# Second graph-attention layer: target rows rebuilt per edge from gathered sums, sums scattered into the nodes' products, messages' edge terms accumulated by TensorE

## The diff under test

The table of the sums is now `d_y` of each layer itself, with one column more (the place) and spare rows at its end, which are cleared in the preparation; nothing else is cleared. The scattered sums contain the target's own product, which the gather stage works out by edge, stores in `e_y`, and the scatter stage loads and adds. The aggregation loads one table and adds nothing. Layer 0's gather stage also stores the targets' normed rows in `e_h`. While the aggregation of layer 0 (8 steps of edges) and the second node stage (17 steps) run, GpSimd gathers the sums of the edges' targets from `d_y` and stores them by edge in `e_yd`. Layer 1 uses the same gather stage as layer 0: it gathers the sources' rows only, and works the targets' rows out from `e_yd`, the batch norm's coefficients and `e_h`. The edge terms' product with `wmsg` leaves the gather stage of layer 1: the features are stored as `f_t`, and in the message stage TensorE accumulates their product in the bank that the messages' other product uses.

```diff
-    d_y = dram("d_y", [N, D])
+    d_y = [dram(f"d_y{layer}", [N + SPARE, AGG]) for layer in range(2)]
...
+    f_t = dram("f_t", [D, ESTEP, K * P])
+    e_h = dram("e_h", [E, D])
+    e_y = dram("e_y", [E, D])
+    e_yd = dram("e_yd", [E, AGG])
     z_t = dram("z_t", [D, ESTEP, K * P])
...
+                sp.wait_ge(s_zero.sem, s_zero.at(1))
+                for layer in range(2):
+                    sp.dma_start(d_y[layer][N:N + SPARE, :].rearrange("(p t) d -> p (t d)", p=P), zero[:, :])\
+                        .then_inc(s_spare.sem, 16)
+                sp.wait_ge(s_spare.sem, s_spare.at(32))
 
...
+    def gathered_sums(name, lo, hi):
...
+        def pool_(pool):
+            ring = room["ring"]
+
+            def store(j):
+                r = j % R
+                pool.wait_ge(s_g[r].sem, s_g[r].at(16 * K * (j // R + 1)))
+                pool.nop(nofuse=True)
+                pool.dma_start(e_yd.rearrange("(p t) d -> p t d", t=ET)[:, (lo + j) * K:(lo + j + 1) * K, :], ring[:, r])\
+                    .then_inc(s_st[r].sem, 16)
+
+            for j in range(n):
+                r = j % R
+                if j >= R:
+                    pool.wait_ge(s_st[r].sem, s_st[r].at(16 * (j // R)))
+                for k in range(K):
+                    t = (lo + j) * K + k
+                    pool.indirect_dma_start(out=ring[:, r, k, :], out_offset=None, in_=d_y[0],
+                                            in_offset=GATHER(ap=dst_idx[:, t:t + 1], axis=0)).then_inc(s_g[r].sem, 16)
+                if j:
+                    store(j - 1)
+            store(n - 1)
...
                         stored(dve, t, 1)
-                        dve.tensor_copy(buf_out(1, t), ps[:, :, 2 * H:ROW]).then_inc(s_ev.sem, 1)
+                        dve.tensor_copy(buf_out(1, t)[:, :, 1:AGG], ps[:, :, 2 * H:ROW]).then_inc(s_ev.sem, 1)
...
-            if kind == "first":
-                @block.gpsimd
-                def _(pool):
-
-                    table = t_agg.rearrange("(p t) d -> p (t d)", t=(N + SPARE) // P)
-                    w = 2 * CLEAR * AGG
-
-                    def clear(c):
-                        pool.dma_start(table[:, c * w:(c + 1) * w].rearrange("p (a w) -> p a w", a=2),
-                                       blank[:, :, :]).then_inc(s_clear.sem, 16)
-
-                    woven.pool(pool, clear)
-                    pool.wait_ge(s_clear.sem, s_clear.at(16 * 8))
...
-                    in_two(sp, held[:, bass.ds(t.s * K, K), :], rows(d_y, t.s), s_y[t.c % 4])
-                    in_two(sp, c[:, t.c % 4, :, 0:AGG], rows(t_agg, t.s), s_c[t.c % 4])
+                        if store_pos:
+                            sp.wait_ge(s_at.sem, s_at.at(t.s - 3))
+                            sp.nop(nofuse=True)
+                    in_two(sp, c[:, t.c % 4, :, 0:AGG], rows(table, t.s), s_c[t.c % 4])
...
-                def add(t):
-                    dve.wait_ge(s_y[t.c % 4].sem, s_y[t.c % 4].at(32 * (t.turn(4) + 1)))
-                    dve.wait_ge(s_c[t.c % 4].sem, s_c[t.c % 4].at(32 * (t.turn(4) + 1)))
-                    if pos is not None:
-                        dve.tensor_copy(pos[:, bass.ds(t.s * K, K)], c[:, t.c % 4, :, 0])
-                    dve.tensor_tensor(c[:, t.c % 4, :, 1:AGG], c[:, t.c % 4, :, 1:AGG], held[:, bass.ds(t.s * K, K), :],
-                                      ALU.add).then_inc(s_h.sem, 1)
-
-                pipeline(dve, NSTEP, [(0, add)], 4)
-
-            if beside is not None:
-                @block.gpsimd
-                def _(pool):
-                    beside.pool(pool)
+                def place_of(t):
+                    loaded(dve, t)
+                    dve.tensor_copy(pos[:, bass.ds(t.s * K, K)], c[:, t.c % 4, :, 0]).then_inc(s_at.sem, 1)
+
+                if store_pos:
+                    pipeline(dve, NSTEP, [(0, place_of)], 4)
...
+                    loaded(act, t)
...
+                    loaded(pe, t)
...
-    def gather_both(outer, name, table, e, e_self):
...
-                    gather_step(pool, s, [(src_idx, table, xs[:, b], ROW, s_g[0][b]),
-                                          (dst_idx, table, xd[:, b], ROW, s_g[1][b])])
...
-                    dve.tensor_tensor(zr[:, b], xs[:, b, :, 0:D],
-                                      xd[:, b, :, 0:D], ALU.subtract)
-                    dve.tensor_tensor(e[:, :, at], xs[:, b, :, D:D + H].rearrange("p k h -> p h k"),
-                                      xd[:, b, :, D + H:ROW].rearrange("p k h -> p h k"), ALU.add)
-                    dve.tensor_tensor(e_self[:, :, at], xd[:, b, :, D:D + H].rearrange("p k h -> p h k"),
-                                      xd[:, b, :, D + H:ROW].rearrange("p k h -> p h k"),
-                                      ALU.add).then_inc(s_used.sem, 1)
...
+                def fetch_own(t):
+                    r = t.c % 4
+                    if t.after(4):
+                        sp.wait_ge(s_h.sem, s_h.at(t.s - 3))
+                        sp.nop(nofuse=True)
+                    in_two(sp, yd[:, r], by_step(e_yd, t.s), s_ld[r])
+                    in_two(sp, hr[:, r], by_step(e_h, t.s), s_ld[r])
+
+                def store_own(t):
+                    sp.wait_ge(s_h.sem, s_h.at(t.s + 1))
+                    sp.nop(nofuse=True)
+                    in_two(sp, by_step(e_h, t.s), hd[:, t.b], s_ho[t.b])
 
                 def store(t):
+                    sp.wait_ge(s_po.sem, s_po.at(t.s + 1))
+                    sp.nop(nofuse=True)
+                    in_two(sp, by_step(e_y, t.s), po[:, t.b, :, 2 * H:ROW], s_yo[t.b])
                     sp.wait_ge(s_z.sem, s_z.at(t.s + 1))
                     sp.nop(nofuse=True)
                     sp.dma_start(z_t[:, bass.ds(t.s, 1), :], zk[:, t.b, :]).then_inc(s_zo[t.b].sem, 16)
 
-                pipeline(sp, ESTEP, [(0, mlp.fetch), (5, store)], 4)
+                if layer == 0:
+                    pipeline(sp, ESTEP, [(0, edge.fetch), (2, store_own), (5, store)], 4)
+                else:
+                    pipeline(sp, ESTEP, [(0, edge.fetch), (0, fetch_own), (3, edge.store), (5, store)], 4)
...
+                def second_rows(t):
...
+                    c = Chain(dve, s_dve, 2, t.s)
+                    dve.wait_ge(s_ld[r].sem, s_ld[r].at(64 * (t.turn(4) + 1)))
+                    y = yd[:, r, :, 1:AGG]
+                    c.link(dve.tensor_tensor(y, y, wide_of(bn_s), ALU.mult))
+                    c.link(dve.tensor_tensor(y, y, wide_of(bn_t), ALU.add))
+                    if t.after(2):
+                        dve.wait_ge(s_td.sem, s_td.at(t.s - 1))
+                    dve.scalar_tensor_tensor(hd[:, t.b], y, 0.0, hr[:, r], ALU.max, ALU.add).then_inc(s_h.sem, 1)
...
                 def take(t):
                     at = bass.ds(t.s * K, K)
-                    now = lg[:, t.b]
+                    now = po[:, t.b]
                     dve.wait_ge(s_mm.sem, s_mm.at(t.s + 1))
-                    c = Chain(dve, s_lg, 1, t.s)
-                    c.link(dve.tensor_copy(now, pO[:, :, :]))
-                    dve.wait_ge(s_g[t.c % R].sem, s_g[t.c % R].at(16 * K * (t.turn(R) + 1)))
-                    dve.tensor_tensor(e_self[:, :, at], now[:, :, 0:H].rearrange("p k h -> p h k"),
-                                      now[:, :, H:2 * H].rearrange("p k h -> p h k"), ALU.add)
-                    dve.tensor_tensor(e[:, :, at], xs[:, t.c % R, :, D:D + H].rearrange("p k h -> p h k"),
-                                      now[:, :, H:2 * H].rearrange("p k h -> p h k"), ALU.add).then_inc(s_used.sem, 1)
+                    if t.after(2):
+                        dve.wait_ge(s_yo[t.b].sem, s_yo[t.b].at(32 * t.q))
+                    dve.tensor_copy(now.rearrange("p (a k) c -> p a k c", a=2),
+                                    pO[:, :, 0:HALF * ROW].rearrange("p a (k c) -> p a k c", k=HALF)).then_inc(s_po.sem, 1)
                     dve.wait_ge(s_ts.sem, s_ts.at(t.s + 1))
                     dve.wait_ge(s_hT.sem, s_hT.at(t.s + 1))
                     if t.after(2):
@@ -1510,9 +1501,19 @@
                     dve.tensor_tensor(zk[:, t.b, :].rearrange("d (a n) -> d a n", a=2), pT[:, 1, :, 0:HALF * P],
                                       hdT[:, t.c % 4, :].rearrange("d (a n) -> d a n", a=2),
                                       ALU.subtract).then_inc(s_z.sem, 1)
-
-                pipeline(dve, ESTEP, [(1, scale), (5, take), (0, stats)], 4)
-                mlp.coefficients(dve)
+                    dve.wait_ge(s_po.sem, s_po.at(t.s + 1))
+                    dve.wait_ge(s_g[t.c % R].sem, s_g[t.c % R].at(16 * K * (t.turn(R) + 1)))
+                    dve.tensor_tensor(e_self[:, :, at], now[:, :, 0:H].rearrange("p k h -> p h k"),
+                                      now[:, :, H:2 * H].rearrange("p k h -> p h k"), ALU.add)
+                    dve.tensor_tensor(e[:, :, at], xs[:, t.c % R, :, D:D + H].rearrange("p k h -> p h k"),
```

(169 more changed lines are left out.)

248 lines of the change are left out of this document (90 added, 158 removed).

## The computation

```
# block 0, twice
h = (x @ W).reshape(N, H, D)
e = leaky_relu(alpha_src[src] + alpha_dst[dst], 0.2)      # alpha = <h, a>, per head
alpha = segment_softmax(e, dst)
out = segment_sum(h[src] * alpha, dst).mean(heads) + b
x = relu(batch_norm_over_nodes(out)) + x_res
# block 3
edge_feat = mlp(edge_attr, W_edge)                        # relu, then norm over all edges
message = mlp(concat(x[row], x[col], edge_feat), W_msg)
x = x + segment_sum(message, col) + mlp(x, W_node)
```

## Baseline

| what | value |
|---|---|
| median of 3 runs | 6521.05 us (6518.26 to 6524.36) |
| profiled execution, its own time | 6509.61 us |
| its span | 6507.9 us |
| granted TensorE clock, mean | 0.614 of full speed |
| busy, share of the span | PE 49%, weight loads 41%, VectorE 57%, ScalarE 32%, GpSimd 58% |
| device memory | 529.77 MB read, 442.13 MB written, 149 GB/s over the span |

### Its profile

One profiled execution on the slowest core, in us unless ns is written; L12 is line 12 of the kernel. 1 busy time (PEld: TensorE's weight loads), 2 busy tenths in 40 slices (PEclk: granted clock), 3 DMA queues, 4 the chain that ended last, 5 costly groups with the idle time before them and its releaser, 6 DMA issues. The chain is left out here.

```text
span 6507.9 us, 71374 instructions
## 1 busy us (share of the span) xinstructions
PE 3161.2 (49%) x15368; PEld 2668.3 (41%) x15368; DVE 3683.1 (57%) x10416; ACT 2056.5 (32%) x4727; POOL 3779.5 (58%) x2837
## 2 busy tenths in 40 slices
PE   4666656565333364756423440255565665434300
PEld 4554423465222232756323340255565665434300
DVE  5432366275000364289556768875657876676754
ACT  4554311121111111256345560462224555301000
POOL 6846557102777377661288842448856813388687
PEclk8655577687555576555555555556767787756555
DMA  7942222987222223989799980555547867857632
GB/s 188 256 132 54 53 60 57 198 221 207 69 67 67 54 64 72 204 202 252 197 214 240 250 207 7 113 135 134 142 133 199 234 208 224 234 137 196 162 78 69
DMA packets 896029, 974.62 MB, mean 150 GB/s; under 512 B 602117, under 2 KB 688854, under 8 KB 894175
## 3 DMA queue, kind: packets, MB, share of 16 engines
q1 hardware_dynamic: 708664, 793.75, 47.0%
q0 software_dynamic: 187136, 178.49, 12.6%
HBM read 529.77 MB, written 442.13 MB: 149 GB/s over the span
## 5 line engine op out<-in xcount | busy, mean ns | idle before, releaser
L1207 POOL DMA_INDIRECT t_agg<-edges_sums,out_idx x400 | 475.5, 1189 | 284.5 <-DVE edges_sums L1651 163.2
L1814 POOL DMA_INDIRECT totals<-t_c,now_idx x400 | 524.1, 1310 | 192.5 <-issue 145.8
L1200 POOL DMA_INDIRECT edges_xs<-t_x,src_idx x200 | 239.5, 1197 | 472.1 <-POOLq L616 411.2
L1736 PE MATMUL edges_pY<-edges_w,edges_zc 96*125 96x384 f32 x800 | 392.9, 661 | 225.9 <-DVE edges_msg L1672 187.9
L1854 POOL DMA_INDIRECT own_xs<-t_g,src_idx x200 | 254.9, 1275 | 302.0 <-POOLq L671 241.1
L1736 PEld LDWEIGHTS edges_pY<-edges_w,edges_zc 96*125 96x125 f32 x800 | 198.8, 256 | 418.0 <-DVE edges_msg L1672 220.9
L1200 POOL DMA_INDIRECT edges_xs<-t_h,src_idx x200 | 239.7, 1198 | 196.0 <-POOLq L547 71.1
L1390 DVE TENSOR_TENSOR edges_zr<-edges_xs,edges_xd 125x768 f32<-125x768 f32 x25 | 23.9, 958 | 573.1 <-DMA edges_xd<-t_x,dst_idx 550.3
L403 POOL DMA_INDIRECT place<-t_pos,src_idx x200 | 269.0, 1345 | 124.9 <-issue 84.5
L1672 DVE SCALAR_TENSOR_TENSOR edges_msg<-edges_pY,edges_al,edges_msg 125x96 f32<-125x96 f32 x1200 | 296.3, 309 | 79.6 <-ACT edges_msg L1720 78.8
L2426 POOL DMA_INDIRECT out_dram<-out_x,fin_idx x201 | 271.4, 1350 | 97.8 <-issue 97.2
(11 more groups left out here) (529 smaller groups left out, 10602.1 us busy)
## 6 DMA issues: line engine op xcount, KB each, us to landing
t_g<-third_out SPq DMA_DIRECT2D x50, 700.0 KB
agg_c<-t_agg SPq DMA_DIRECT2D x100, 339.5 KB
held<-d_y SPq DMA_DIRECT2D x100, 336.0 KB
fourth_in<-t_g SPq DMA_DIRECT2D x100, 336.0 KB
t_agg<-first_blank POOLq DMA_DIRECT2D x8, 2462.9 KB, 19.3
z_t<-edges_zk SPq DMA_DIRECT2D x50, 375.0 KB
edges_zc<-z_t SPq DMA_DIRECT2D x50, 375.0 KB
t_h<-first_h SPq DMA_DIRECT2D x50, 364.0 KB
```

Source lines behind the costliest of these rows:

```text
L1200: pool.indirect_dma_start(out=ring[:, k, 0:w], out_offset=None, in_=table, in_offset=GATHER(ap=idx[:, s * K + k:s * K + k + 1], axis=0))\
L1207: pool.indirect_dma_start(out=t_agg, out_offset=GATHER(ap=out_idx[:, s * K + k:s * K + k + 1], axis=0), in_=sums[:, k, :], in_offset=None) ...
L1736: last = pe.matmul(pY[:, k, 0:H * D], zc[:, t.c % 4, k * P:(k + 1) * P], w[:, :], start=True, stop=True)
L1814: pool.indirect_dma_start(out=rows_[:, t, :], out_offset=None, in_=table, in_offset=GATHER(ap=now_idx[:, t:t + 1], axis=0)).then_inc(s_g[r ...
```

## Timing with the edit

Change in run time: -4.7%.

The changed kernel takes 6214.17 us (median of 4 runs, 6210.21 to 6219.9) where the kernel before took 6522.7 us (4 runs): a ratio of 0.9528, 95% interval 0.9512 to 0.9545, or 308.5 us less. The profiled execution has a span of 6217.9 us, 290.0 us less than the one before.

What follows compares the result with a forecast made beforehand. The prediction took most stages to be set by transfers or by GpSimd's issue of indirect transfers. Its terms, 240 + 48 - 35 + 45 + 45 + 65 - 15 = 393 us gained, gave 6128 us, range 6030 to 6230.

Steps and rivals of the forecast that it cites:

- GpSimd's issue sets the gather stage: Layer 1's gather: dropping 200 of 400 GpSimd gathers leaves about 380 us, a gain of 240 us.
- The longer chain through VectorE, TensorE and ScalarE: New gather stage: slower only if this paces it at 24 us a step and contention doubles second node stage; 6560 us, slower 0.02.
- The moved gathers cost traffic beside stages whose transfers are full: Second node stage: it only gains traffic, 136 gathers and their stores; 35 us lost.
- Half the loads and VectorE's addition leave the aggregations: Aggregations: the first falls to about 135 us, a gain of 48; the second loses half its bytes, a gain of 45.
- The first node stage no longer clears a table: First node stage: without clearing 20 MB its gathers floor it; a gain of 45 us.
- Gather of layer 0 and the scatters: Scatter stages get one VectorE addition a step, the first gather stage more stores; 15 us lost.
- TensorE takes GpSimd's addition over in the message stage: Message stage: VectorE's 104 us wait for GpSimd's addition gives way to eight small products a step; a gain of 65 us.
- Nothing else moves: Remaining stages up to the message stage: no term in the sum, forecast difference 0 us.

## Review

### Why the prediction was right in the total and wrong in one stage

The forecast was 393 us less (6128 us, range 6030 to 6230); the median fell by 308.5 us to 6214.17. The main cause of the gain is that the second layer's gather stage issues 200 indirect transfers from GpSimd instead of 400. The stage fell from 618 to 361 us. With the other 200 gathers put back into it, and taken from the two stages beside which they now run, it took 625 us, and the kernel 6405 us. The changed kernel stands at about 6206 us there, 0.9528 of the 6513 us that the kernel before took in the same session.

- **GpSimd's issue sets the gather stage; 240 us gained.** Right: 257 us by the traces, 264 us when the gathers were put back alone. The longer chain through VectorE, TensorE and ScalarE in the new stage, which the forecast named as the way to a slower kernel, did not pace it: GpSimd waited 22 us for it. The gathers that are left took 1.32 us each, and not the 1.20 us of the kernel before; the last section says where. The Trainium skill, in "Perfetto Trace Analysis", section "DMA Instruction — SWDGE (GPSIMD)", says that the recorded end of such an instruction is the end of writing descriptors, and not of the movement of data. The trace agrees: the last gather beside the second node stage ended at 1496.5 us, and the store of its rows waited for them until 1500.5 us. With 400 gathers in the stage they took 1.24 us each while the transfer engines were busy for only 0.38 of the time (95 GB/s), so it is their number that counts.
- **The moved gathers cost traffic beside stages whose transfers are full; 35 us lost in the second node stage.** Right in kind, short in size: 54 us. The stage's loop grew by 44 us (220 to 264) at 267 and 273 GB/s; without the gathers it was 221 us. VectorE waited 52.5 us for its stores to land, and 2.8 us without the gathers. Another 8 us came from the preparation of weights (4.7 us before, 13.1 after, from the last store to the first gather), which the new gather stage does and the old one did not.
- **Half the loads and VectorE's addition leave the aggregations; 48 and 45 us gained.** 35 and 33 us. For the first one the forecast took TensorE's 111 us and the issue of 64 gathers as the bound. TensorE's part fell to 93 us as its granted clock rose from 0.75 to 0.86, and the gathers cost what had no term: 31 us (101 us without them, 132 with), in which TensorE waited for its loads 36.2 us instead of 16.5. The second ends with its place gathers, as forecast.
- **The first node stage no longer clears a table; 45 us gained.** 57 us, and 72 us for the clearing alone when it was put back, in a single run. The stage now ends 13 us behind its last gather, where it ended 71 us behind it, so its gathers are its floor, as forecast.
- **Gather of layer 0 and the scatters; 15 us lost.** 17 us gained: the gather stage became 24 us shorter. GpSimd waited 40 us there for its buffers (for VectorE's use of the logits) where it had waited 70 us (for TensorE's transposes of the sources); which of the reordered waits did it was not tried. The scatters lost 4.7 and 1.8 us.
- **TensorE takes GpSimd's addition over in the message stage; 65 us gained.** This step failed: 28 us lost. It took 65 of the 104 us that VectorE waited for GpSimd's addition as gain, and did not ask when the operand of TensorE's new products would arrive. The load of a step's edge features is issued behind a store that must land (4.9 us) and behind 1.5 MB of other loads. The old load stood in the same place, but GpSimd needed it only after its gathers, and it was waited for once, 9.7 us. TensorE needs it ahead of 7.0 us of products, which are ahead of VectorE's 11 us; TensorE waited 151.4 us for it. With the load issued two steps earlier, and nothing else changed, the loop took 296 us instead of 398 (371 before the change) and the kernel 6106 us. That is 75 us less than the old loop, a little more than the gain that had been forecast, with all the added products. With the old message stage put back alone (adding a table of the same size with other values) the kernel took 6184 us, 22 us less than with the new one.
- **Nothing else moves.** The unchanged stages between took 26 us more in this trace. In the five traces of kernels with the same code there, the time from the second aggregation to the message stage varies from 3044 to 3067 us, and this trace is the longest; the mean, 3057 us, is still 17 us above the kernel before less its 33 us. What of it is scatter of single executions stays open.

On the failed step, the Trainium skill, in "DMA: Bandwidth & Descriptors", section "Anatomy of one DMA — SWDGE (gpsimd) path", says of a transfer that GpSimd issues that "any semaphore wait happens on the issuing sequencer before dispatch". The trace agrees, for the transfers that SyncE issues: its queue waited 329.9 us for VectorE and 85.1 us for landing stores, each ahead of a load of features that had a free buffer and needed neither.

By the traces the forecast missed by 393 - 290 = 103 us, of which the message stage is 93.5 us. The other errors were up to 32 us each: terms that came out better by 61 us in all and worse by 71 us. That they nearly cancel, and that the time stays inside the range, by 16 us, is in part luck.

### What to carry to other kernels

A stage whose time is the number of indirect transfers is shortened by moving transfers to stages where the issuing engine is idle, and what they cost there is traffic: here 74 us for 264. When work moves from one engine to another, move its operand's load too: ask what stands ahead of that load in its in-order queue, and how long the chain behind its new consumer is. A wait that is taken away is a gain only after the wait that comes next has been looked for.

### What the runs showed of the hardware

In the first aggregation, with the same 804 records of TensorE, its granted clock was 0.75 with VectorE's addition ahead of every step, 0.86 without it, and 0.95 with GpSimd's gathers gone too, and its busy time fell from 110 to 93 to 82 us. TensorE's waits inside the loop fell with them: 54.0 us for the addition, then 36.2 and 16.5 us for the loads. These clocks are means between half speed (1.2 GHz) and full speed (2.4 GHz): without the gathers the first 11 us show 0.59, with 8.5 us of waiting ahead of the first product, and all later stretches 1.00.

The issue of a gather took longer where VectorE worked beside it, and not where the transfer engines were full. Beside the first aggregation these show a share of 1.14, but VectorE is busy for only 10.6 of 132 us: 1.21 us a gather, and none over 1.24. In the gather of layer 1 after the change, 48 of the 200 gathers took over 1.3 us (1.70 us in the mean). Each of them overlaps one of the three instructions by which VectorE works on `edges_yd`; the 149 that overlap none took 1.20 us. Beside the second node stage (1.46 us in the mean), all 67 that took over 1.3 us overlap VectorE's work on `held`. This is read from overlaps; no run changed VectorE's work alone. Two of the slow ones, from the timeline after:

```profile
1653.82 1.20 POOL L1239 DMA_INDIRECT edges_xs<-t_x,src_idx  x1 [0.30 <-issue]
...
1655.69 0.95 DVE L1483 TENSOR_TENSOR edges_yd<-edges_yd,bn_s 125x768 f32<-125x768 f32 x1
...
1656.07 1.65 POOL L1239 DMA_INDIRECT edges_xs<-t_x,src_idx  x1 [1.04 <-DVE edges_e L1508]
...
1656.67 0.96 DVE L1484 TENSOR_TENSOR edges_yd<-edges_yd,bn_t 125x768 f32<-125x768 f32 x1
...
1657.76 0.96 DVE L1487 SCALAR_TENSOR_TENSOR edges_hd<-edges_yd,edges_hr 125x768 f32<-125x768 f32 x1
...
1658.02 1.76 POOL L1239 DMA_INDIRECT edges_xs<-t_x,src_idx  x1 [0.30 <-issue]
...
1660.09 1.20 POOL L1239 DMA_INDIRECT edges_xs<-t_x,src_idx  x1 [0.30 <-issue]
```
